# Moving the routed additions and the turning of the gated rows in the first batch of a last layer

**Profile.** The page is one execution under the profiler, slowest core; times in us unless marked ns, Lnnn a source line. Parts: engine busy times, 40 slices in busy tenths (PEclk is TensorE's granted clock), DMA queues, the critical chain, the costliest instruction groups (busy, mean ns, idle before and its releaser), DMA issues. The chain is left out here.

```text
span 3625.2 us, 43497 instructions
## 1 busy us (share of the span) xinstructions
PE 3213.1 (89%) x14628; PEld 1934.1 (53%) x14628; DVE 2598.1 (72%) x3488; ACT 1804.9 (50%) x3413; POOL 1402.6 (39%) x956
## 2 busy tenths in 40 slices
PE   7869898999996888799999999999999887997995
PEld 3347644333333555455555555555555456785763
DVE  7853678877765888377777877777777754665786
ACT  5544333666662445355655555555655332664220
POOL 1121179000000000166666667666666644223540
PEclk9878999999998999899999999999999988998998
DMA  3136636222218200254445444444454356665321
GB/s 128 48 119 243 246 118 157 56 59 61 56 29 177 29 1 1 90 168 152 165 154 168 158 165 161 154 153 166 152 168 137 105 194 197 241 249 190 140 70 58
DMA packets 229750, 478.69 MB, mean 132 GB/s; under 512 B 36239, under 2 KB 69647, under 8 KB 213664
## 3 DMA queue, kind: packets, MB, share of 16 engines
q1 hardware_dynamic: 223296, 459.19, 39.6%
q0 software_dynamic: 6240, 16.81, 1.3%
HBM read 387.51 MB, written 92.06 MB: 132 GB/s over the span
## 5 line engine op out<-in xcount | busy, mean ns | idle before, releaser
L2346 POOL TENSOR_TENSOR l2x_inflow<-l2x_dtu,l2x_rows_b 128x512 f32<-128x512 f32 x256 | 431.5, 1686 | 330.9 <-DVE l2x_state L2235 308.7
L178 POOL TENSOR_TENSOR ln_work<-ln_work,minus_half 128x4 f32<-128x4 f32 (+1 forms) x34 | 33.2, 976 | 1044.9 <-DVE ln_work L166 1044.8
L2235 DVE TENSOR_TENSOR_SCAN l2x_state<-l2x_decay,l2x_inflow 128x512 f32<-128x512 f32 x256 | 381.7, 1491 | 17.2 <-ACT l2x_decay L2109 17.2
L1305 DVE TENSOR_REDUCE l1x_mx<-psum 128x2 f32<-128x1024 f32 x256 | 308.3, 1219 | 96.0 <-PE psum L1147 94.5
L2362 POOL TENSOR_TENSOR l2x_y_sum<-l2x_y_sum,l2x_state 128x512 f32<-128x512 f32 x224 | 342.1, 1527 | 33.0 <-DVE l2x_state L2244 33.0
L2049 ACT ACTIVATE l2x_probs<-psum,l2x_soft,l2x_norms 128x512 f32<-128x512 f32 x256 | 195.5, 775 | 319.4 <-DVE l2x_soft L2173 319.4
L1262 ACT ACTIVATE l1x_split<-psum 128x1024 f32<-128x1024 f32 x256 | 262.0, 1024 | 154.8 <-PE psum L1147 154.8
L126 PE MATMUL psum<-l2x_probs_t,l2x_v_tok 128*128 128x512 f32 x512 | 240.5, 614 | 31.5 <-ACT l2x_probs_t L212 25.9
L2244 DVE TENSOR_TENSOR l2x_state<-l2x_state,l2x_rows_c 128x512 f32<-128x512 f32 x256 | 252.6, 987 | 6.7 <-issue 0.3
L126 PE MATMUL psum<-l2x_xt,l2x_wq 128*128 128x512 f32 x512 | 231.0, 595 | 7.7 <-issue 6.3
L126 PE MATMUL psum<-l2x_kt,l2x_qt 128*128 128x512 f32 x512 | 230.5, 593 | 4.0 <-ACT l2x_probs L2049 4.0
(11 more groups left out here) (446 smaller groups left out, 7359.5 us busy)
## 6 DMA issues: line engine op xcount, KB each, us to landing
l2x_rows_b<-l3x_xd_dram SPq DMA_DIRECT2D x256, 256.0 KB, 3.6
l2x_rows_c<-l3x_xd_dram SPq DMA_DIRECT2D x256, 256.0 KB, 3.5
l2w_raw<-l_w SPq DMA_DIRECT2D x38, 1024.0 KB, 6.2
l2x_wkv<-l2x_kv_dram SPq DMA_DIRECT2D x32, 1024.0 KB, 7.0
l2w_raw<-l_w SPq DMA_DIRECT2D x38, 512.0 KB, 4.6
l1x_heads_dram<-l1x_stage SPq DMA_DIRECT2D x32, 512.0 KB, 3.3
l2x_wq<-l_wq SPq DMA_DIRECT2D x16, 1024.0 KB, 7.1
l2x_wo<-l_wo SPq DMA_DIRECT2D x16, 1024.0 KB, 5.4
```

What stands on the lines that cost most here:

```text
L1305: main.drain(dve.tensor_reduce(mx[:, gg % 2, :, j, t], g["psum"][:, b:b + 2, :], AX.X, ALU.max), f"m{n}_0", banks=2)
L2235: dve.tensor_tensor_scan(state[:, s % KEPT, :], decay[:, s % 3, :], inflow[:, s % 3, :], 0.0, ALU.mult, ALU.add).then_inc(scan_done, 1)
L2346: pool.tensor_tensor(inflow[:, s % 3, :], dtu[:], rows_b[:, s % 3, :], ALU.mult).then_inc(inflow_ready, 1)
```

**Starting point.**

| what | value |
|---|---|
| median of three runs | 3630.9 us (3624.12 to 3637.68) |
| profiled execution | 3627.06 us |
| its span | 3625.2 us |
| TensorE, VectorE, ScalarE, GpSimd busy | 89%, 72%, 50%, 39% |
| mean granted TensorE clock | 0.943 of full speed |
| the same, 3342 to 3355 us | 0.56 |
| TensorE busy, 3342 to 3355 us | 3.19 of 13 us |

**Task.**

```python
# layer 2, feed-forward: routed experts (top 2 of 8) and a shared expert, added to x
shared = jax.nn.silu(x @ sw_gate.T) * (x @ sw_up.T) @ sw_down.T
...
expert_out = jnp.einsum('teh,te->th', y, combine)
shared = jax.nn.sigmoid(x @ gate_w.T) * shared
out = expert_out + shared
...
# layer 3: the scan's rows times silu(z), z the normalized x, added to x;
# then rows rounded to fp8 in blocks of 128, times a weight, added to x
def silu(x):
    return x * jax.nn.sigmoid(x)
...
s = jnp.max(jnp.abs(xb), axis=1, keepdims=True) / MAXVAL
q = (xb / s).astype(jnp.float8_e4m3fn)
return (q.astype(jnp.float32) * s).reshape(x_flat.shape)
```

**Patch.** For the first batch alone, VectorE adds the routed rows before it multiplies piece 6's up products, and TensorE makes piece 6's down products before it turns the gated rows. The bank order and VectorE's order of the two residual additions follow. The other batches are as they were.

```diff
@@ order
-            if stage == 1:
+            if stage == 1 and b:
                 order += [(f"o{b}_{t}", "dve") for t in range(ST)]
             if i:
                 order += [(f"dn{n - 1}_{t}", "dve") for t in range(ST)]
+            if i == 1:
+                order += [(f"o0_{t}", "dve") for t in range(ST)]
@@ TensorE
-                if stage == 1:
+                if stage == 1 and b:
                     y_turned(b)
                 if i:
                     shared_down(n - 1)
+                if i == 1:
+                    y_turned(0)
@@ VectorE
                 if stage == 0:
+                    if b == 0:
+                        add_routed(0)
                     shared_up(n)
-                    add_routed(b)
+                    if b:
+                        add_routed(b)
                     if i:
                         shared_down(n - 1)
...
                 if stage == 1:
                     gate(b)
                     shared_up(n)
-                    gated_residual(b)
+                    if b:
+                        gated_residual(b)
                     shared_down(n - 1)
+                    if b == 0:
+                        gated_residual(b)
                     norm_x(b)
```

**After the run.** The edit hardly moved the run time (-0.21%).

The changed kernel takes 3618.83 us (median of 20 runs, 3613.62 to 3635.04); the kernel before, timed again beside it, 3625.56 us. The ratio is 0.9979 with a 95% interval of 0.9971 to 0.9988, so the gain is about 7 us (4 to 11). The profiled execution's span fell from 3625.2 to 3618.1 us. The stage's first up product starts at 3314.54 us before and at 3314.45 after, so the gain lies behind it.

The account below looks back on a forecast made before the run. TensorE was not the limit: it idled 12.34 us for VectorE's late gating product. 5.5 us to the gate plus 3.4 us of waits make 8.9; 3630.9 - 8.9 = 3622 us, range 3612 to 3632.

Parts of the forecast that it names:

- To the gate: First batch, last stage: additions in VectorE's idle time move norm and gate 5.5 us earlier, not 10.
- The reason given for it: GpSimd's program puts the norm's power behind the weight and hidden subtractions, which end at 3338.9; it began at 3344.42 before.
- The additions' price: VectorE's eight routed additions: 11.83 us beside GpSimd's subtractions, about 6 us alone, so ending at about 3329.5.
- From gate to next norm: VectorE's 13.1 us there included 3.4 us of waits for down products, which will be there already.
- Kept to the end: VectorE runs without a break to the rounded rows TensorE waits for, so the 8.9 us shift should stay.
- the forecast's way to the other side: Additions, norm and rounding steps meet GpSimd's subtractions at new places, 5.2 us each; three more cost 15.5 us, giving 3638.

**Why the time came out within the forecast, and which of its steps did not hold.**

The main cause of the gain is the earlier place of the eight routed additions, in VectorE's idle time ahead of the first up products. With that alone the last stage was 6.0 us shorter in the trace, of 7.0 us with the whole change; the program took 3624.55 us against 3628.60 (ratio 0.9987, 0.9973 to 1.0000), and 0.9979 (0.9971 to 0.9988) with the whole change. Turning the gated rows behind the down products gave nothing that can be measured alone (0.9999, 0.9986 to 1.0012). On top of the additions it has 1 us more in one pair of traces; the two intervals of the time overlap, so that this 1 us is not shown.

The forecast was a gain of 8.9 us: 5.5 to the gate, 3.4 from the gate to the next norm, and all of it kept to the end. Measured were 6.7 us between the medians and 7.0 in the stage's traces. (The forecast of 3622 us was counted from 3630.9, a median of three runs; the median of 20 was 3625.56, so the changed kernel came out lower, at 3618.83, with a smaller gain.) The traces add up as follows:

| stretch of the stage | before | additions alone | order alone | whole change |
|---|---|---|---|---|
| first up product to gate | 34.92 | 28.61 | 34.50 | 28.39 |
| gate to next norm | 13.12 | 13.13 | 8.80 | 8.79 |
| next norm to the rounded rows' turning | 29.95 | 29.95 | 36.36 | 31.64 |
| turning to the last weight's first product | 7.40 | 7.40 | 8.81 | 9.01 |
| from there to the end | 225.27 | 225.57 | 224.92 | 225.82 |

- **To the gate.** Forecast 5.5 us, measured 6.5. The direction of the step was right: the additions ended 12.4 us earlier, but the gate could not follow, because of GpSimd's subtractions. With one of these cut from 2048 to 128 columns, the norm's power ended 3.7 us earlier. The 1 us more came because the subtractions ended at 3337.40 us; the forecast had kept their old end, 3338.9.
- **The reason given for it was only half of it.** The forecast said that the power stands behind the subtractions in GpSimd's program. In the changed kernel it began 0.38 us after they ended, and waited in this time for VectorE: the seven small steps of the norm that it needs took 5.70 us beside the subtractions, in place of 0.99 without. With the power put first, it ended 4.7 us earlier in the stage, and the gate came 1.4 us later: the norm's last step on VectorE took 8.03 us in place of 1.92 beside the subtractions that now followed. Either way the gate waits until they are done.
- **The additions' price.** Forecast: 11.83 us because of GpSimd's subtractions, and about 6 without them. With the long subtraction cut in the kernel before they took 7.66 us, and in the changed kernel 8.21, as another of GpSimd's subtractions lies there: one addition beside it took 2.88 us, where the median is 0.74. They ended at 3328.4 us; the forecast was 3329.5.
- **From gate to next norm.** Forecast 3.4 us, measured 4.3, the same with the order alone. The 3.4 us of waits went as forecast, and the four additions of the gated rows took 2.72 us in place of 3.31.
- **Kept to the end: this step failed.** The forecast had VectorE run without a break to the rounded rows, so that the shift of 8.9 us would stay. VectorE did run so, but some of its steps became longer. The next norm came 10.9 us earlier within the stage, but 1.7 us went from there to the turning, 1.6 us to TensorE's clock and 0.5 us later. With the additions alone the two stretches take 29.95 and 7.40 us, as before. The first loss comes with the new order: the three kernels with the old order have 29.95 us there, the five with the new one 31.6 to 36.5. For the second this is not shown (see the point on the clock).
- **The rounding steps.** One small scaling of 16 elements a partition took 3.84 us in the changed kernel, until GpSimd's subtraction beside it was over; of the other steps one became longer (3.26 to 4.38 us) and some shorter (one of 4.36 took 2.29), so that 1.7 us remain. With the order alone it is worse: two steps took 5.50 and 6.47 us in place of 1.23 and 4.36. That is the forecast's way to the other side, meetings with the subtractions at new places: it is what ate the order's 4.3 us there, and took 1.7 of them in the whole change. The Trainium skill, SBUF — State Buffer, section "Who interferes with whom", says that a VectorE instruction with two inputs in SBUF, or in a mode that uses two ports, and a GpSimd instruction that reads SBUF share a port, and that one of them waits for the whole of the other. The traces agree: with the order alone, a step of 1.23 us took 5.50 us, as it began 1.5 us into a subtraction of 5.93 us.
- **The clock.** TensorE waited 2.87 us at a new place, then 3.24 us before the rounded rows, and came out of it with a granted clock of 0.64 of full speed over the next 3.8 us, where the matmuls of 0.40 us took 0.63, at the lower of its two levels (1.2 and 2.4 GHz). Before, with one wait of 2.66 us, it was 1.00. With 12 repeated matmuls put into the second wait, 0.42 us of it stayed, the clock was 1.00, and the stretch took 7.39 us in place of 9.01. So the clock is what cost the 1.6 us. But in the kernel before with the one subtraction cut, the same wait of 2.66 us was followed by a clock of 0.63, and the stretch took 9.01 us there as well. So the new wait is not needed for the loss; whether the kernel before as it stands has it in some executions was not seen.

So the size of the gain came near in part by luck: the first two terms were each about 1 us too small, and the loss of 3.8 us behind them was left out; the two errors have opposite signs.

Open: why the timing of the order alone shows no loss while its one trace has 2.7 us; in how many executions of each kernel the clock falls ahead of the rounded rows, which moves the stage by 1.6 us; and whether the rest of 0.5 us is more than a difference between two executions.

**What to carry to other kernels.**

Work that needs only an early load belongs into an engine's first idle time; here it shortened the chain for which TensorE, the busiest engine, waited. Read the gain at the next point where two engines meet, and follow it to the end: a shift moves every later step against the other engine's long instructions, and where VectorE and GpSimd work side by side that can take back more than was won (6.4 us for 4.3 in the trace of the order alone). Two changes that are made together need not be the sum of their parts: in one trace each, the stage was 6.0 us shorter with the first, 2.7 us longer with the second, and 7.0 us shorter with both.

**What the runs showed of the hardware.**

- A VectorE instruction of 16 elements a partition (0.17 us otherwise) took 3.84 us beside a GpSimd subtraction of 4.62 us, and one of 4 elements (0.17 us otherwise) took 2.91 us, so a short step can wait as long as a long one. The reduction of 2048 elements just ahead of it lasted into the same subtraction and took its usual 2.29 us.
- A multiplication and subtraction with scalars for each partition, which reads one tensor (the norm's last step), also waited: 8.03 us in place of 1.92 for four.
- Waits of 2.87 and 3.24 us on TensorE, some 10 us of work apart, were followed by a clock of 0.64 over 3.8 us. A wait of 2.66 us was followed by 1.00 in two traces and by 0.63 in a third, with TensorE busy for over 30 us ahead of it in all three, so that the length of the wait alone does not tell.
